# Attention as column tiles of 32 tokens, kv rotations one a step, and the output product kept by ScalarE and added in DRAM

## What was changed

`attend` makes each product of 128 tokens by 64 columns as four column tiles of 32 tokens. The three kv rotations that stood in step 4 are made one in each step. For units 0 to 5, `finish` is no longer made: ScalarE writes product plus bias to a new tile `o_out` (`keep_o`), the sum of x and feed-forward in `y` is stored as it is, and a GpSimd transfer adds `o_out` to it in DRAM (`add_o`). Waits on `y_ready` that guard PSUM become waits on `o_kept`. Units 6 and 7 are still finished by VectorE.

```diff
-    Q_SLOTS, U_SLOTS, Y_SLOTS = 4, 5, 4
+    Q_SLOTS, U_SLOTS, Y_SLOTS, O_SLOTS = 4, 5, 2, 2
+    SUMMED = U - 2
+        o_out = sb("o_out", [P, O_SLOTS, C, BLK])
...
             def store_y(c):
-                sp.wait_ge(y_ready, 2 * c + 2)
+                if c < SUMMED:
+                    sp.wait_ge(res_loaded[c % Y_SLOTS], 16 * (c // Y_SLOTS + 1))
+                else:
+                    sp.wait_ge(y_ready, 2)
                 sp.dma_start(out[c], y[:, c % Y_SLOTS]).then_inc(stored[c % Y_SLOTS], 16)
...
             for s in range(1, U):
-                if s > LAG:
-                    store_y(s - 1 - LAG)
+                if s > 1:
+                    store_y(s - 2)
...
+            for i in range(O_SLOTS):
+                sp.wait_ge(added[i], 16 * len(range(i, SUMMED, O_SLOTS)))
...
+            def add_o(c):
+                pool.wait_ge(o_kept, 2 * c + 2)
+                pool.wait_ge(stored[c % Y_SLOTS], 16 * (c // Y_SLOTS + 1))
+                nc.gpsimd.dma_start(out[c], o_out[:, c % O_SLOTS], accum_op=ALU.add).then_inc(added[c % O_SLOTS], 16)
...
             for s in range(1, U):
                 c = c_of(s)
                 carry(s)
+                if c_of(s - 1) is not None:
+                    add_o(c - 1)
                 if c is not None:
                     rstd_o(c, 0)
                     rstd_o(c, 1)
-                if c == 0:
-                    for p in range(1, NBLK):
-                        turn_kv(p)
+                if c is not None and c + 1 < TAIL:
+                    turn_kv(c + 1)
...
+            add_o(TAIL - 1)
             turn_kv(TAIL + 1)
...
+                elif c == TAIL + 1:
+                    add_o(TAIL)
+            add_o(SUMMED - 1)
...
+            def keep_o(c, j):
+                act.wait_ge(w_done, 2 * c + j + 1)
+                wait(act, added[c % O_SLOTS], 16 * (c // O_SLOTS))
+                nc.scalar.activation(o_out[:, c % O_SLOTS, j], w_ps(c)[j][:], ACT.Identity, bias=bout[:, j:j + 1]
+                                     ).then_inc(o_kept, 1)
...
             for s in range(1, U):
                 a, f, c = s, f_of(s), c_of(s)
+                if c_of(s - 1) is not None:
+                    keep_o(c - 1, 0)
+                    keep_o(c - 1, 1)
...
-                if c_of(s - 1) is not None:
-                    finish(c - 1, 0)
-                    finish(c - 1, 1)
                 rotate_k(a, 0)
...
                     for g in range(GROUPS):
-                        ins = nc.tensor.matmul(o_ps(c, h)[:, i * D + g * R:i * D + (g + 1) * R],
-                                               q_rot[:, c % Q_SLOTS, g, t * P:(t + 1) * P], kv[:, g], start=True, stop=True)
+                        for m in range(BLOCKS):
+                            n0 = t * P + m * G
+                            ins = nc.tensor.matmul(o_ps(c, h)[m * G:(m + 1) * G, i * D + g * R:i * D + (g + 1) * R],
+                                                   q_rot[:, c % Q_SLOTS, g, n0:n0 + G], kv[:, g], start=True, stop=True,
+                                                   skip_group_check=True)
                 ins.then_inc(o_done, 1)
...
-                wait(pe, y_ready, 2 * n_c - 1)
+                wait(pe, o_kept, 2 * n_c - 1)
                 proj_qu(q_ps[1], Q0 + P, q_proj)
```

More of the change, by code:

```diff
@@ L175, in lrpe_block_kernel @@
         stored = [sem(f"stored{i}") for i in range(Y_SLOTS)]
+        added = [sem(f"added{i}") for i in range(O_SLOTS)]
         zeroed = sem("zeroed")
@@ L211, in lrpe_block_kernel @@
             sem(n) for n in ("o_done", "z_ready", "z_turned", "aff_ready", "gated_ready"))
-        g_hi_ready, g_lo_ready, w_done, y_ready = (sem(n) for n in ("g_hi_ready", "g_lo_ready", "w_done", "y_ready"))
+        g_hi_ready, g_lo_ready, w_done, o_kept, y_ready = (
+            sem(n) for n in ("g_hi_ready", "g_lo_ready", "w_done", "o_kept", "y_ready"))
         block = ctx.enter_context(nc.Block())
@@ L285, in _ @@
                     swap_kv(s // NBLK)
-            store_y(TAIL - 1)
             load_last()
-            for c in range(TAIL, U - 1):
-                store_y(c)
+            store_y(U - 2)
             last = U - 1
-            sp.wait_ge(y_ready, 2 * last + 1)
+            sp.wait_ge(y_ready, 3)
             sp.dma_start(out[last][:, 0], y[:, last % Y_SLOTS, 0]).then_inc(stored[last % Y_SLOTS], 16)
             for i, at in enumerate((first, second)):
-                sp.wait_ge(y_ready, 2 * last + 2 + i)
+                sp.wait_ge(y_ready, 4 + i)
                 sp.dma_start(out[last][:, 1, at], y[:, last % Y_SLOTS, 1, at]).then_inc(stored[last % Y_SLOTS], 16)
@@ L665, in _ @@
             tanh_r(F6, TAIL, 1)
+            keep_o(C3, 0)
+            keep_o(C3, 1)
             high_xk(F7)
@@ L679, in _ @@
             relu_k(F7, 1)
+            keep_o(C4, 0)
             square_k(F7, 0)
+            keep_o(C4, 1)
             affine(C5, 0)
@@ L689, in _ @@
             tanh_r(F7, U, 1)
+            keep_o(C5, 0)
             affine(C6, 0)
@@ L695, in _ @@
             norm_o(C7, 1)
+            keep_o(C5, 1)
             affine(C7, 0)
@@ L1037, in _ @@
             low_ka(F6, 1)
-            finish(C3, 0)
-            rotate_q(C7, 0)
-            finish(C3, 1)
             stats_o(C4, 0)
@@ L1043, in _ @@
             mix_xr(F7)
+            rotate_q(C7, 0)
             gate_v(F6, 0)
@@ L1054, in _ @@
             low_xr(F7)
-            finish(C4, 0)
             gate_u(C5, 0)
@@ L1060, in _ @@
             stats_o(C6, 1)
-            finish(C4, 1)
             low_g(C5, 1)
@@ L1064, in _ @@
             low_ka(F7, 1)
-            finish(C5, 0)
             gate_u(C6, 0)
@@ L1069, in _ @@
             stats_o(C7, 1)
-            finish(C5, 1)
             low_g(C6, 0)
@@ L1271, in _ @@
                     turn_xn(s + 1)
-                wait(pe, y_ready, 2 * n_c)
+                wait(pe, o_kept, 2 * n_c)
                 proj_qu(u_ps[0], U0, u_proj)
@@ L1326, in _ @@
             mix_v(F6, 0)
-            pe.wait_ge(y_ready, 2 * C3 + 1)
+            pe.wait_ge(o_kept, 2 * C3 + 1)
             mix_v(F6, 1)
@@ L1333, in _ @@
             attend(C5, 1)
-            pe.wait_ge(y_ready, 2 * C3 + 2)
+            pe.wait_ge(o_kept, 2 * C3 + 2)
             mix_k(F7, 0)
@@ L1348, in _ @@
             mix_r(F7, 0)
-            pe.wait_ge(y_ready, 2 * C4 + 1)
+            pe.wait_ge(o_kept, 2 * C4 + 1)
             mix_r(F7, 1)
-            pe.wait_ge(y_ready, 2 * C4 + 2)
+            pe.wait_ge(o_kept, 2 * C4 + 2)
             mix_o(C5, 0)
@@ L1361, in _ @@
             mix_v(F7, 0)
-            pe.wait_ge(y_ready, 2 * C5 + 1)
+            pe.wait_ge(o_kept, 2 * C5 + 1)
             mix_v(F7, 1)
             turn_z(C7)
-            pe.wait_ge(y_ready, 2 * C5 + 2)
+            pe.wait_ge(o_kept, 2 * C5 + 2)
             mix_o(C6, 0)
@@ L1370, in _ @@
             mix_o(C7, 0)
-            pe.wait_ge(y_ready, 2 * C6 + 1)
+            pe.wait_ge(y_ready, 1)
             mix_o(C7, 1, last_ps[0], first)
```

## What the kernel has to compute

```python
xn = layernorm(x)
q, k, v, u = split(xn @ Wqkvu.T + bqkvu)
q, k = lrpe(silu(q)), lrpe(silu(k))         # lrpe(t) = [t * cos(theta * n), t * sin(theta * n)], per head
o = (q @ k.T) @ v                           # no softmax, so also q @ (k.T @ v)
attn = (u * (layernorm(o) * ln_w + ln_b)) @ Wout.T + bout
xr, xk = mix of xn with the token before    # mu_r, mu_k
ffn = sigmoid(xr @ W_r) * (square(relu(xk @ W_k)) @ W_v)
out = x + attn + ffn
```

## Baseline

| what | value |
|---|---|
| time of the profiled execution | 265.3 us |
| span of its trace | 263.4 us |
| granted TensorE clock, mean | 0.997 |
| TensorE (PE) busy | 249.1 us, 95% |
| VectorE (DVE) busy | 209.1 us, 79% |
| ScalarE (ACT) busy | 185.6 us, 70% |
| GpSimd (POOL) busy | 63.9 us, 24% |
| chain that ended last, by engine | PE 57%, ACT 15%, DVE 11%, issue 8%, DMA 3% |
| ScalarE idle before `k_sb`, released by TensorE, 106 to 199 us | 22.9 us in 13 waits |
| `finish` on VectorE (L909) | 15 of 128x512, 742 ns each |
| transfer that adds x to `y` (GpSimd queue) | 7 of 512 KB, 5.2 us from issue to landing |
| store of `y` | 7 of 512 KB, 2.9 us |

### Its profile

One profiled execution on the slowest core, in us unless ns is written; L12 is line 12 of the kernel. 1 busy time (PEld: TensorE's weight loads), 2 busy tenths in 40 slices (PEclk: granted clock), 3 DMA queues, 4 the chain that ended last, 5 costly groups with the idle time before them and its releaser, 6 DMA issues.

```text
span 263.4 us, 6171 instructions
## 1 busy us (share of the span) xinstructions
PE 249.1 (95%) x2260; PEld 205.7 (78%) x2260; DVE 209.1 (79%) x483; ACT 185.6 (70%) x349; POOL 63.9 (24%) x81
## 2 busy tenths in 40 slices
PE   8798999699999999989999999999999999999993
PEld 8576886487778778968789887988889778888973
DVE  3797793895699679968988589676977589989795
ACT  2868888849938974879168971889356792988760
POOL 2130200050013003379314005040114104862100
PEclk9999999999999999999999999999999999999998
DMA  6805125216604530472060801443060702331014
GB/s 246 343 37 134 32 54 114 74 10 136 178 0 83 129 113 20 82 166 76 1 159 17 226 4 32 130 96 68 0 159 4 159 4 100 94 68 44 39 80 159
DMA packets 10221, 24.18 MB, mean 92 GB/s; under 512 B 1616, under 2 KB 2512, under 8 KB 10064
## 3 DMA queue, kind: packets, MB, share of 16 engines
q1 hardware_dynamic: 9040, 20.03, 26.3%
q0 software_dynamic: 1008, 3.67, 8.2%
q10 hardware_dynamic: 144, 0.10, 0.1%
HBM read 10.94 MB, written 4.19 MB: 57 GB/s over the span
## 4 chain that ended last, share of the span: by engine, by line
PE 57%; ACT 15%; DVE 11%; issue 8%; DMA 3%; POOL 3%; SPq 2%; DVEq 0%; ACTq 0%; POOLq 0%
PE tok_ps L1121 14%; PE ch_ps L1139 14%; PE ch_ps L1132 8%; PE ch_ps L1164 7%; PE tok_ps L1190 6%; PE turn_ps L1200 2%; ACT x_in L400 2%; DVE kv_acc L825 2%; PE kv_ps L1177 2%; SPq L265 2%; ACT xn_t L414 1%; PE tok_ps L1126 1%; DVE stats L709 1%; POOL rstd L321 1%; ACT q_aff L432 1%
## 5 line engine op out<-in xcount | busy, mean ns | idle before, releaser
L424 ACT ACTIVATE k_sb<-tok_ps 128x256 f32<-128x256 f32 x32 | 12.3, 385 | 40.0 <-PE tok_ps L1126 39.8
L312 POOL TENSOR_TENSOR rstd<-ve,neg_half 128x4 f32<-128x4 f32 (+1 forms) x9 | 9.8, 1088 | 107.5 <-DVE nmr L721 107.5
L321 POOL TENSOR_TENSOR rstd<-ve,neg_half 128x2 f32<-128x2 f32 x16 | 18.2, 1136 | 47.4 <-DVE nmr L737 47.4
L1132 PE MATMUL ch_ps<-xn_hi,w_hi 128*128 128x512 f32 x64 | 26.1, 407 | 0.0
L1132 PE MATMUL ch_ps<-xn_lo,w_hi 128*128 128x512 f32 x64 | 25.3, 395 | 0.0
L1132 PE MATMUL ch_ps<-xn_hi,w_lo 128*128 128x512 f32 x64 | 25.3, 395 | 0.0
L801 DVE TENSOR_TENSOR k_rot<-k_sb,rot 128x512 f32<-128x512 f32 x32 | 21.4, 684 | 4.0 <-ACT k_sb L424 3.2
L1121 PE MATMUL tok_ps<-w_hi,xn_hi 128*128 128x512 f32 x64 | 20.3, 399 | 1.1 <-issue 0.6
L1121 PE MATMUL tok_ps<-w_hi,xn_lo 128*128 128x512 f32 x64 | 20.1, 396 | 0.0
L1121 PE MATMUL tok_ps<-w_lo,xn_hi 128*128 128x512 f32 x64 | 20.1, 395 | 0.0
L807 DVE TENSOR_TENSOR q_rot<-q_rot,rot_t 128x1024 f32<-128x1024 f32 x16 | 18.9, 1217 | 0.3 <-ACT rot_t L536 0.3
(11 more groups left out here) (170 smaller groups left out, 704.1 us busy)
## 6 DMA issues: line engine op xcount, KB each, us to landing
q_rot<-q_aff SPq DMA_DIRECT2D x64, 128.0 KB, 2.3
y<-x_cm POOLq DMA_DIRECT2D x7, 512.0 KB, 5.2
out<-y SPq DMA_DIRECT2D x7, 512.0 KB, 2.9
x_in<-x_tm SPq DMA_DIRECT2D x6, 512.0 KB, 3.3
q_rot<-w_qkvu SPq DMA_DIRECT2D x2, 512.0 KB, 4.8
q_rot<-w_mix SPq DMA_DIRECT2D x1, 1024.0 KB, 8.0
x_in<-x_tm SPq DMA_DIRECT2D x2, 256.0 KB, 3.4
k_act<-x_tm SPq DMA_DIRECT2D x1, 512.0 KB, 6.0
```

Of the source, the lines that this page charges most:

```text
L321: nc.gpsimd.tensor_tensor(rstd2[:, at], ve2[:, at], neg_half[:, at], ALU.pow).then_inc(rstd2_ready, 1)
L424: nc.scalar.activation(k_sb[:, t], tok_ps[t % 2][:, 0:D], ACT.Silu).then_inc(k_ready, 1)
L1132: ins = nc.tensor.matmul(ps[:], w_parts[wp][:, c, w0:w0 + P], x_parts[xp][:, c], start=c == 0 and (xp, wp) == (0, 0), stop=c == C - 1 and ...
```

## Measured

Change in run time: +2.2%.

The changed kernel takes 271.11 us (median of four runs, 269.96 to 271.52) against 265.19 us before: ratio 1.0218, 95% interval 1.0205 to 1.023. It is slower by 5.9 us. The profiled execution took 271.52 us, with a span of 269.7 us against 263.4 us.

The account below looks back on a forecast made before the run. The prediction took TensorE to set the pace from the first attention unit on. From 265.3 us it took 6.4 us in the steady steps and 2.0 us in the tail, giving 256.9 us, between 253.5 and 261.0.

Parts of the forecast that it names:

- The attention of a unit falls from 3.68 us to about 2.1 us: One unit's product of q with kv on TensorE, 3.68 us, was taken to need 2.1 us as column tiles, saving 1.6 us.
- The saving in the steady steps, 1.6 us in each of four, comes off the end because TensorE is busy all the time: Four units' attention in the steady steps, where TensorE is busy 30.50 of 30.50 us: 6.4 us were to come off.
- 2.0 us come off the tail, held back only by ScalarE: Tail, the other four units: of 6.98 us of attention on the chain 3 us could go; 2.0 us were counted.
- ScalarE's `keep_o` costs only a part of the tail's gain: Tail: ScalarE, already busy 10.67 of 12 us, also keeps output products, about 0.7 us each; steady steps have room for them.
- The kv rotations and the stores lie off the chain: One kv rotation a step and the stores were taken to lie off the chain; no size was given.
- Slower only if the last adding transfer lands after the end: End of kernel: sixth unit's adding transfer lands after the last store, at some 267 us; chance of slower 0.05.

## Looking back

### Why the prediction was wrong

The measured outcome: 5.9 us slower, where 8.4 us faster was forecast. Its main cause is the column tiles. With all of the attention put back to 128-token products and the rest of the change kept the kernel took 267.07 us instead of 271.11 us. The tiles made TensorE faster where ScalarE set the pace, and quadrupled the instructions of a unit's attention, 64 to 256 matmul and load records in 2.0 us. TensorE then waited for instructions, and their 16 KB blocks held up small transfers on which the tail hangs. With only unit 4's attention put back the kernel took 267.57 us, and the last exchange of kv halves 2.0 us instead of 3.35 us. The second cause is ScalarE's added work in the tail: without the tiles the rest of the change still costs 1.7 us, and the interval between the transposes of units 5 and 6 takes 10.53 us instead of 8.84 us. In the tail of the profiled executions the parts are 45.53 us before, 47.51 us with the whole change but no tiles, 47.95 us with tiles in all units but unit 4, and 50.52 us with the whole change.

The two causes are not independent: the tiles alone, put into the kernel before, gave 266.11 us, no measurable difference, though the exchange took 3.59 us there. The late exchange by itself accounts for 1.36 us of the changed kernel's tail. Another 1.4 us lie in GpSimd's rotation behind it, 3.8 us instead of 2.4 us before and 2.0 us with the tiles alone. VectorE, without `finish` and with a faster attention, starts `xr_mix` 3.6 us after unit 4's attention begins, against 6.0 us before and with the tiles alone, so the late rotation runs beside it and both are slowed. That this is the reason is argued from the traces; no run moved VectorE's operations alone.

Point by point:

- **The attention of a unit falls from 3.68 us to about 2.1 us.** Right: 2.01 us.
- **The saving in the steady steps, 1.6 us in each of four, comes off the end because TensorE is busy all the time.** This is the step that failed. With TensorE busy for 30.50 of 30.50 us in such a step, the prediction took all that is saved there as gained. Of the 6.4 us, 0.8 us arrived. In step 4 nothing did: VectorE reaches the statistics of the attention 3.2 us after the attention starts, before and after (109.52 against 106.27 us, 111.53 against 108.38 us), so the chain from there over ScalarE to the second feed-forward product did not move, and TensorE's wait for ScalarE's `u_sb` grew from 1.00 to 2.46 us. Steps 5 and 6 gave 1.05 and 0.54 us. There TensorE is still busy, 28.88 of 29.22 and 28.56 of 29.11 us, and its own work got longer: from the first product after the attention to the next transposes 3.27 and 3.53 us instead of 2.9 us, and the kv collection 1.68 and 1.52 us instead of 1.23 and 1.29 us. Two waits for instructions that stand in these stretches, 0.23 and 0.47 us, are part of it. Step 7 became 0.8 us longer, with the last spread of q taking 3.60 us instead of 2.32 us, again with an instruction packet in its window, and TensorE waiting 0.94 us for instructions and 0.91 us for ScalarE's `k_act`.
- **2.0 us come off the tail, held back only by ScalarE.** The sign is wrong: the tail took 50.52 us from unit 4's attention, against 45.53 us. The prediction held that the wait for the second kv and its rotation would not shrink; it never priced that it could grow. It grew by 2.6 us up to the transposes of unit 4, by 1.36 us in the exchange of kv halves and by 1.4 us in GpSimd's rotation, while what follows them is 0.2 us shorter.
- **ScalarE's `keep_o` costs only a part of the tail's gain.** Mis-sized. With the old attention and the new `keep_o` the interval between the transposes of units 5 and 6 went from 8.84 to 10.53 us, because two writes of 0.7 us stand in ScalarE's queue ahead of the next unit's affine step. What it frees on VectorE is wasted: VectorE waits 2.96 us for ScalarE there, 1.13 us before. In the steady steps, where the prediction saw room for it, it cost nothing: 111.58 us against 111.60 us.
- **The kv rotations and the stores lie off the chain.** The same 111.58 us against 111.60 us with the old attention bear it out for the steady steps; neither was tried alone.
- **Slower only if the last adding transfer lands after the end.** Not what happened. These transfers take 6.4 us, and leaving all six out of the kernel (the output then lacks the product of units 0 to 5) left the tail as long as before, 51.1 against 50.5 us.

Two things stay open. In the profiled execution the granted clock was 0.50 from 28 to 31 us, after a wait of 1.77 us for instructions (1.22 us before), and the first attention came 2.1 us late. None of the other five kernels with tiled attention shows this in its profile, one of them after a wait of 1.76 us, so how many of the changed kernel's runs had it is not known. Nor is it known whether the change brings it about. Where unit 4's attention was put back the profile has no early dip either, so up to 2.1 of the 3.5 us between the two kernels may be this dip and not unit 4, and so of the 4.0 us that the tiles cost as a whole; the 2.6 and 3.0 us in the tail stand without it. And how much of the tail's loss is due to the slowed clock between 228 and 236 us cannot be separated cleanly: filling the pauses brought the clock there back to 1.00 and shortened the tail by only 0.4 us, but the clock then fell later, to 0.66 from 248 to 251 us, and that kernel shifted its instruction stream too and took 272.74 us.

### What to carry to other kernels

A TensorE that is busy all of a step does not show that the step gets shorter with it: follow the next engine's queue from the faster instruction to the wait that it feeds, and subtract only what that engine can give. Even where TensorE stays busy, splitting matmuls to win array time multiplies instructions, and what is won can go in waiting for them; count how many are consumed per microsecond, and look at the instruction queue's packets beside every small transfer that something waits for. Moving work from a busy engine to a less busy one still costs its full length where it stands ahead of a waiting item in the other's queue.

### What the runs showed of the hardware

Four column tiles of 32 columns overlap with 64 moving columns too: 128 records in 2.01 us, 63 ns for four, between the 41 ns at 33 columns and twice that.

TensorE's program came in blocks of 16 KB, 18 before and 24 after; the 1536 matmul and load records added are six times 256. The Trainium skill, "Runtime: NRT & Kernel Launch", section "Instruction fetch mechanics", says that instructions are fetched in 16 KiB blocks of 256 over a queue of the engine's own; the trace agrees. It also says there that the fetch is hidden because issue is slower than the refill. Here it was not: where 256 instructions are used up in 1.3 to 2 us, TensorE stopped for 0.2 to 2.35 us within or behind them, and in all 29 such pauses of the eight traces it went on 1.2 to 1.6 us after a block had arrived. Such a block also travels in the way of data: a single 16 KB packet in the window of the last exchange of kv halves went with 3.3 to 3.8 us in four kernels, where the four without one took 2.0 us. Of 480 spreads of q, every one above 3.2 us had such a packet in its window, but 47 of the 65 with one were not above.

GpSimd is slower beside VectorE: in the changed kernel its operations of 128x256 took 1.0 to 1.6 us beside VectorE's `xr_mix` and `q_rot` and 0.6 to 0.7 us for the next unit, beside VectorE's statistics. These two took 1.77 and 1.64 us there, against 1.41 and 1.21 us before.

Pauses of TensorE can cost more than themselves: after the two of 2.7 us in the tail the granted clock was 0.50 for 5 us, and eight transposes took 1.97 us instead of 1.09 us. What this cost in time is open.
